# Attention on one core: a third row bank in the denominators' bank, four weight slots, negative maxima on VectorE, the joined sum after the next scores

**Trace summary.** How to read it: one execution, slowest core, us unless ns; L and a number is a source line. 1 busy time by engine, 2 the same in 40 slices (tenths; PEclk the granted TensorE clock), 3 DMA queues, 4 the chain that set the end, 5 groups by cost and what they waited for, 6 DMA issues and landing times.

```text
span 5372.6 us, 46128 instructions
## 1 busy us (share of the span) xinstructions
PE 4270.7 (79%) x17066; PEld 1927.4 (36%) x17066; DVE 3697.6 (69%) x4928; ACT 2142.5 (40%) x2631; POOL 2007.1 (37%) x681
## 2 busy tenths in 40 slices
PE   5688966889668886688866889668886698866988
PEld 2244422443224432244322443224432244322443
DVE  6765777657776568765687656876568675686756
ACT  4233442335424354243542435424354242542435
POOL 3531535415344053440534505445054350443504
PEclk7799976999779997799977999779997799977999
DMA  0021100210002100022000220001200112001120
GB/s 37 1 56 24 25 8 0 56 33 16 8 6 51 42 7 8 9 48 46 3 8 9 48 48 1 8 16 40 48 1 8 25 31 47 1 8 24 25 47 9
DMA packets 62963, 125.86 MB, mean 23 GB/s; under 512 B 18825, under 2 KB 21001, under 8 KB 62482
## 3 DMA queue, kind: packets, MB, share of 16 engines
q1 hardware_dynamic: 62738, 122.91, 9.8%
HBM read 12.23 MB, written 8.39 MB: 4 GB/s over the span
## 4 chain that ended last, share of the span: by engine, by line
PE 48%; DVE 29%; issue 10%; ACT 6%; SPq 3%; POOL 2%; DMA 2%; DVEq 0%; ACTq 0%; POOLq 0%
DVE mx L954 10%; PE PS L1279 9%; PE PS L1321 8%; PE PS L1116 7%; PE PS L1369 6%; DVE work L846 3%; DVE work L848 3%; PE PS L1175 3%; PE PS L1213 3%; ACT PT L624 3%; PE PS L1401 2%; PE PS L1091 2%; PE PS L1330 2%; SPq L290 2%; POOL work L392 1%
## 5 line engine op out<-in xcount | busy, mean ns | idle before, releaser
L954 DVE TENSOR_REDUCE mx<-PS 128x1 f32<-128x512 f32 x2048 | 1337.2, 686 | 430.5 <-PE PS L1279 426.3
L624 ACT ACTIVATE PT<-PS 128x1024 f32<-128x1024 f32 x1024 | 1005.7, 1022 | 692.3 <-PE PS L1369 665.3
L1279 PE MATMUL PS<-KS,QS 96*128 96x512 f32 x2048 | 901.7, 483 | 188.2 <-DMA KS<-piece 84.6
L408 POOL TENSOR_TENSOR piece<-PT 128x2048 f32<-128x2048 f32 x48 | 219.9, 4581 | 2068.1 <-ACT PT L624 2068.1
L408 POOL TENSOR_TENSOR piece<-piece,PT 128x2048 f32<-128x2048 f32 x192 | 877.6, 4571 | 59.3 <-ACT PT L624 48.0
L388 POOL TENSOR_TENSOR work<-work,Crep 128x1024 f32<-128x1024 f32 x256 | 616.3, 2409 | 392.6 <-DVE work L846 192.7
L1369 PE MATMUL PS<-QS,KS 98*128 98x512 f32 x2048 | 680.7, 424 | 46.3 <-DMA QS<-nm 23.2
L1279 PEld LDWEIGHTS PS<-KS,QS 96*128 96x128 f32 x2048 | 379.7, 198 | 807.9 <-DVE mx L954 564.7
L1213 PE MATMUL PS<-dstk,sel 128*128 128x512 f32 (+1 forms) x640 | 317.1, 570 | 322.3 <-DVE work L848 132.8
L1321 PE MATMUL PS<-PT,Vt 128*32 128x512 f32 x4096 | 548.0, 607 | 27.4 <-ACT PT L624 27.4
L542 ACT ACTIVATE PS<-PS,Aneg 128x1024 f32<-128x1024 f32 x256 | 278.3, 1087 | 628.4 <-PE PS L1213 597.8
(11 more groups left out here) (203 smaller groups left out, 5201.2 us busy)
## 6 DMA issues: line engine op xcount, KB each, us to landing
QS<-piece SPq DMA_DIRECT2D x384, 128.0 KB, 2.4
KS<-piece SPq DMA_DIRECT2D x384, 128.0 KB, 2.4
xin<-x SPq DMA_DIRECT2D x8, 1024.0 KB
out<-xr SPq DMA_DIRECT2D x8, 1024.0 KB, 4.0
W<-wpack SPq DMA_DIRECT2D x2, 1024.0 KB
QS<-nm SPq DMA_DIRECT2D x128, 8.0 KB, 1.9
W<-wpack SPq DMA_DIRECT2D x1, 576.0 KB
W<-wpack SPq DMA_DIRECT2D x2, 256.0 KB
```

Of the source, the lines that this page charges most:

```text
L408: pool.tensor_tensor(total, first, PT[:, i % 3, :, :], ALU.add).then_inc(sum_pool.sem, 1)
L624: act.activation(PT[:, i % 3, 2 * pr:2 * pr + 2, :], PS[:, 2 + 2 * pr:4 + 2 * pr, :], ACT.Exp, scale=SCALE).then_inc(p_sb.sem, 1)
L954: dve.tensor_reduce(mx[:, at, cc:cc + 1], PS[:, row_slot(n, cc), :], AX.X, ALU.max).then_inc(r_max.sem, 1)
L1279: pe.matmul(PS[:, row_slot(n, cc), :], QS[0:kd, c, h, q * P:q * P + P], KS[0:kd, h, cc * N:cc * N + N], start=True, stop=True).then_inc(r_ ...
```

**Old kernel.**

| | us |
|---|---|
| median of 3 runs | 5378.12 (5370.28 to 5383.60) |
| profiled execution, its own time | 5374.35 |
| profiled execution, span | 5372.6 |
| TensorE matmul busy | 4270.7 (79%) |
| VectorE busy | 3697.6 (69%) |
| ScalarE busy | 2142.5 (40%) |
| GpSimd busy | 2007.1 (37%) |

**Computes.**

```python
x = x + _L0_conv_ref(_gn(x), ...)          # state-space block
x = x + _L1_conv_ref(_gn(x), ...)          # attention
x = x + _L2_conv_ref(_gn(x), ...)          # dilated convolutions
x = x + _L3_conv_ref(_gn(x), ...)          # attention, with channel norms

# inside _L1_conv_ref (and in the same way _L3_conv_ref)
scores = jnp.einsum('bthe,bThe->bhtT', q, k) / jnp.sqrt(jnp.float32(EMB))
attn = jax.nn.softmax(scores, axis=-1)
out = jnp.einsum('bhtT,bThe->bthe', attn, v)
```

**Modification.**

- Row scores of phases 1 to 3: after the first five halves, in banks 6 and 7, the others take turns in banks 1, 7 and 6. The sixth half waits for the reciprocal of the phase before, since bank 1 holds the denominators till then. In the first rows of an attention four banks are taken one half at a time.
- `PT` has four slots; the logarithm of the denominators is written over bank 1, and `lr` has one row.
- GpSimd adds key steps 0 to 5, and the denominators of steps 6 and 7 are formed directly (steps 4 and 7 before).
- VectorE forms both parts of the negative maxima; ScalarE formed the first one before.
- The joined sum of a phase stands behind the first scores of the next phase, and the reciprocals behind that step's exponentials; the normalization stands at the first row maximum of key step 1.

```diff
--- before.py
+++ after.py
@@ -52,10 +52,13 @@
 HALF_ROWS = (5, 4, 4, 4, 5, 5, 5, 0)
 TURN_AT = 7
 AHEAD = 3
-NORM_AT = 4
+NORM_AT = (1, 0)
+FIRST_ROWS = 5
+ROW_RING = (1, 7, 6)
+PT_RING = 4
 PHASE_ROWS = sum(HALF_ROWS) // NC
 
-POOL_SUMS = (0, 1, 2, 3, 5, 6)
+POOL_SUMS = (0, 1, 2, 3, 4, 5)
 DVE_SUMS = (0, 1, 2, 3, 4, 5, 6)
 SMALL_U = 1.0 / 128
 
...
-            PT = so("PT", [P, 3, GH, N])
+            PT = so("PT", [P, PT_RING, GH, N])
...
-            lr = so("lr", [P, 2, N])
+            lr = so("lr", [P, N])
...
@@ -592,39 +595,29 @@
                     act.activation(Vt[:, 4 * q:4 * q + 4, :].rearrange("p k c -> p (k c)"),
                                    PS[:, 2 * q:2 * q + 2, :].rearrange("p a n -> p (a n)"), ACT.Copy).then_inc(v_sb.sem, 1)
 
-                def neg_max(ph):
-                    n = PHASES * a + ph
-                    act.wait_ge(*mt_ps(b, n + 1))
-                    if ph >= 1:
-                        act.wait_ge(*nm_in(b, 32 * n))
-                    act.activation(nm[:, 0, :], PS[0:PHASE_ROWS, 6, 0:P], ACT.Copy, scale=-1.0).then_inc(nm_head.sem, 1)
-
                 def reciprocals(j):
 
                     act.wait_ge(*pv_ps(b, (j + 1) * KT))
-                    act.activation(lr[:, 0, :], PS[:, 1, :], ACT.Ln).then_inc(den_ln.sem, 1)
+                    act.activation(PS[:, 1, :], PS[:, 1, :], ACT.Ln).then_inc(den_ln.sem, 1)
                     act.wait_ge(*den_ln(b, j + 1))
                     if j % PHASES >= 1:
                         act.wait_ge(*o_raw(b, j))
-                    act.activation(lr[:, 1, :], lr[:, 0, :], ACT.Exp, scale=-1.0).then_inc(den_rc.sem, 1)
-
-                neg_max(0)
+                    act.activation(lr[:, :], PS[:, 1, :], ACT.Exp, scale=-1.0).then_inc(den_rc.sem, 1)
+
                 for ph in range(PHASES):
                     for kt in range(KT):
                         i = key_step(a, ph, kt)
-                        if kt == 0 and ph >= 1:
-                            reciprocals(PHASES * a + ph - 1)
-                        if i % (PHASES * KT) >= 3:
-                            act.wait_ge(*pv_ps(b, i - 2))
-                            done = summed(a, *divmod(i % (PHASES * KT) - 3, KT))
+                        if i % (PHASES * KT) >= PT_RING:
+                            act.wait_ge(*pv_ps(b, i - PT_RING + 1))
+                            done = summed(a, *divmod(i % (PHASES * KT) - PT_RING, KT))
                             if done:
                                 act.wait_ge(*(sum_pool, sum_dve)[done[0]](b, done[1]))
                         for pr in range(2):
                             act.wait_ge(*s_ps(b, 2 * i + pr + 1))
-                            act.activation(PT[:, i % 3, 2 * pr:2 * pr + 2, :], PS[:, 2 + 2 * pr:4 + 2 * pr, :],
+                            act.activation(PT[:, i % PT_RING, 2 * pr:2 * pr + 2, :], PS[:, 2 + 2 * pr:4 + 2 * pr, :],
                                            ACT.Exp, scale=SCALE).then_inc(p_sb.sem, 1)
-                        if kt == TURN_AT and ph < PHASES - 1:
-                            neg_max(ph + 1)
+                        if kt == 0 and ph >= 1:
+                            reciprocals(PHASES * a + ph - 1)
                 reciprocals(PHASES * a + PHASES - 1)
 
             def block2(b):
@@ -961,7 +954,12 @@
                         dve.tensor_reduce(mboth[:, :], mx[:, :, :], AX.X, ALU.max).then_inc(m_both.sem, 1)
 
                 def neg_max(ph):
-                    dve.wait_ge(*nm_head(b, PHASES * a + ph + 1))
+                    n = PHASES * a + ph
+                    dve.wait_ge(*mt_ps(b, n + 1))
+                    if ph >= 1:
+                        dve.wait_ge(*nm_in(b, 32 * n))
+                    dve.tensor_scalar(nm[:, 0, :], PS[0:PHASE_ROWS, 6, 0:P], -1.0, None, ALU.mult).then_inc(nm_head.sem, 1)
+                    dve.wait_ge(*nm_head(b, n + 1))
                     dve.scalar_tensor_tensor(out=nm[:, 1, :], in0=PS[0:PHASE_ROWS, 6, 0:P], scalar=-1.0,
                                              in1=nm[:, 0, :].bitcast(F32), op0=ALU.mult,
                                              op1=ALU.subtract).then_inc(nm_rest.sem, 1)
@@ -989,7 +987,7 @@
                         if kt == TURN_AT:
                             neg_max(ph + 1)
                         for k in range(HALF_ROWS[kt]):
-                            if kt == 0 and k == NORM_AT and ph >= 1:
+                            if (kt, k) == NORM_AT and ph >= 1:
                                 normalize(ph - 1)
                             row_max(*divmod(n, NC))
                             n += 1
@@ -1273,9 +1271,13 @@
                     if c == 0 and q == 0 and cc == 0:
                         pe.wait_ge(*stackedq[g][j](b, (a + 1) * 48))
                         pe.wait_ge(*stackedk[g][j](b, (a + 1) * 48))
-                    ahead = 2 if ph == 0 else 1
-                    if n % PHASE_ROWS >= ahead:
-                        pe.wait_ge(*r_max(b, halves(a, n - ahead, cc) + 1))
+                    at = NC * (n % PHASE_ROWS) + cc
+                    ahead = 2 * NC if ph == 0 else NC if at < FIRST_ROWS else len(ROW_RING)
+                    if ph > 0 and at == FIRST_ROWS:
+                        if ph > 1:
+                            pe.wait_ge(*den_rc(b, PHASES * a + ph - 1))
+                    elif at >= ahead:
+                        pe.wait_ge(*r_max(b, halves(a, n, cc) - ahead + 1))
                     pe.matmul(PS[:, row_slot(n, cc), :], QS[0:kd, c, h, q * P:q * P + P], KS[0:kd, h, cc * N:cc * N + N],
                               start=True, stop=True).then_inc(r_ps.sem, 1)
 
@@ -1307,39 +1309,46 @@
                 pe.wait_ge(*v_sb(b, 2 * a + 2))
                 pe.wait_ge(*ones_in(b, 16))
 
-                def values(i, between, turn=None):
-
+                def place(i):
                     ph, kt = divmod(i % (PHASES * KT), KT)
+                    sums = POOL_SUMS if ph < PHASES - 1 else DVE_SUMS
+                    return ph, kt, [k for k in range(KT) if k not in sums]
+
+                def values(i):
+
+                    ph, kt, direct = place(i)
                     g = ph // NC
-                    sums = POOL_SUMS if ph < PHASES - 1 else DVE_SUMS
-                    direct = [k for k in range(KT) if k not in sums]
                     pe.wait_ge(*p_sb(b, 2 * i + 2))
                     if kt == 0 and ph > 0:
                         pe.wait_ge(*o_raw(b, i // KT))
                     for j in range(GH):
                         h = GH * g + j
-                        ins = pe.matmul(PS[32 * j:32 * j + 32, 0, :], Vt[:, kt, DH * h:DH * h + DH], PT[:, i % 3, j, :],
+                        ins = pe.matmul(PS[32 * j:32 * j + 32, 0, :], Vt[:, kt, DH * h:DH * h + DH], PT[:, i % PT_RING, j, :],
                                         start=(kt == 0), stop=(kt == KT - 1), skip_group_check=True)
                     if kt not in direct:
                         ins.then_inc(pv_ps.sem, 1)
-                    between(1 if kt in direct else 2)
-                    if turn is not None:
-                        turn_max(turn)
-                    if kt in direct:
-                        for j in range(GH):
-                            ins = pe.matmul(PS[32 * j:32 * j + 32, 1, :], ones32[:, :], PT[:, i % 3, j, :],
-                                            start=(kt == direct[0]), stop=False, skip_group_check=True)
-                        if kt == KT - 1:
-                            between(1)
-
-                            if ph < PHASES - 1:
-                                pe.wait_ge(*sum_pool(b, pool_sums(a, ph, len(POOL_SUMS) - 1)))
-                            else:
-                                pe.wait_ge(*sum_dve(b, dve_sums(a, len(DVE_SUMS) - 1)))
-                            for j in range(GH):
-                                ins = pe.matmul(PS[32 * j:32 * j + 32, 1, :], ones32[:, :], acc[:, ph % 2, j, :],
-                                                start=False, stop=True, skip_group_check=True)
+
+                def denominators(i):
+
+                    ph, kt, direct = place(i)
+                    if kt not in direct:
+                        return
+                    for j in range(GH):
+                        ins = pe.matmul(PS[32 * j:32 * j + 32, 1, :], ones32[:, :], PT[:, i % PT_RING, j, :],
+                                        start=(kt == direct[0]), stop=False, skip_group_check=True)
+                    if kt < KT - 1:
                         ins.then_inc(pv_ps.sem, 1)
+
+                def joined_sum(ph):
+
+                    if ph < PHASES - 1:
+                        pe.wait_ge(*sum_pool(b, pool_sums(a, ph, len(POOL_SUMS) - 1)))
+                    else:
+                        pe.wait_ge(*sum_dve(b, dve_sums(a, len(DVE_SUMS) - 1)))
+                    for j in range(GH):
+                        ins = pe.matmul(PS[32 * j:32 * j + 32, 1, :], ones32[:, :], acc[:, ph % 2, j, :],
```

(32 more changed lines are left out.)

**Predicted.** TensorE was taken to bound the phases with row scores; 2.4 us of its waits plus 0.8 at the turn, over 48 phases, give 154 us, less 13 in fourth phases: 5378 to 5237 us. Predicted 5235, range 5165 to 5320.

**Outcome.** The kernel now needs 3.5% less time.

| | before | after |
|---|---|---|
| median, us | 5375.02 (4 runs, 5370.28 to 5383.60) | 5192.33 (4 runs, 5189.85 to 5195.53) |
| span of the profiled execution, us | 5372.6 | 5193.8 |
| TensorE matmul busy, us | 4270.7 | 4154.5 |
| VectorE busy, us | 3697.6 | 3659.1 |

The ratio is 0.9653, 95% interval 0.9642 to 0.9665: 3.5% faster, 183 us.

The account below looks back on a forecast made before the run.

Parts of the forecast that it names:

- the prediction's sum: Whole kernel: 48 phases at 3.2 us give 154 us, fourth phases lose 13 us; 5378 - 154 + 13 = 5237 us.
- TensorE bounds the phases, and only its waits are to be won: First three phases of each attention: TensorE works 30.80 of 33.0 us; its waits go, 2.4 us a phase, not 5.
- 0.3 us in each key step with four row scores, 0.5 in each with five, 2.4 us a phase: Key steps of a phase: the third bank saves 0.3 us in three steps and 0.5 in three others, 2.4 us.
- The turn to the next phase gains 0.8 us net: Turn of a phase, 9.13 us: moved ones matmuls and earlier scores gain; the reciprocal wait returns about 0.9; net 0.8 us.
- The joined sum of the denominators behind the next scores lets the scores start sooner: Turn of a phase: the joined sum follows the next scores, so scores start sooner; part of the net 0.8 us.
- GpSimd's additions, 22.9 us, fit the shorter phase, barely: GpSimd in each phase: its five additions, 22.9 us, still fit a phase of 29.5 us, barely.
- The 29.5 us that it gave the shorter phase: Phase length after the change, as the prediction took it when fitting GpSimd's five additions of 22.9 us.
- All 48 phases with row scores gain alike, 3.2 us: First three phases of each attention: 2.4 + 0.8 = 3.2 us each, 154 us over 48 phases.
- the fourth phase loses 0.8 us to the later normalization: Fourth phase of each attention, without row scores: normalizing later costs 0.8 us, 16 times, 13 us.
- The case that the prediction gave for a slower kernel: Reciprocal wait and GpSimd's later sum each stall TensorE 2 us a phase against 2.4 saved; about 5440 us; slower 0.08.

**Why the prediction was right, and where its steps were too small.**

The main cause of the measured gain of 183 us (5375.02 to 5192.33 us) is the third bank for the row scores. Taken out again, with all else of the change left in, it cost 154 us (5346.75 us); put alone into the kernel before, it gave 132 us (5378.49 to 5246.72 us). With two banks TensorE had to wait for VectorE to read the first of three row scores before it could form the third: VectorE's row maxima held 18.8% of one phase's path, and 2.4% with three banks. The way and the mechanism were forecast; the size, 141 us by the prediction's sum, was too small.

1. *TensorE bounds the phases, and only its waits are to be won, not the 5 us of VectorE's gaps.* Right. A middle phase fell from 32.97 to 28.83 us, and in one such phase TensorE's matmul records cover 28.20 of 28.70 us. With VectorE's row maxima cut to half their columns, 7.6 us less work a phase, the phase fell by another 0.56 us only, so a faster VectorE is worth little more. In the trace of the kernel before, a gap of 0.73 us came back on VectorE in the key steps. The Trainium skill, page Perfetto Trace Analysis, section Identifying Performance Opportunities, says that such consistent bubbles on the engine that should be saturated can mean too little SBUF or PSUM for the next tile; the trace agrees on the cause (a third bank removed most of the wait), though the regular gap stood on VectorE, and the engine to be saturated was TensorE, whose waits were shorter.

2. *0.3 us in each key step with four row scores, 0.5 in each with five, 2.4 us a phase.* The first was right (3.40 to 3.06 us), the second too small: 4.10 us with two banks, 3.40 us with three. The prediction read the 0.55 us wait at the third row score and left out what a restart adds: from the first of three row scores to the scores behind them TensorE took 1.62 us with two banks and 0.80 us with three. Matmuls in a row start 0.23 us apart though the record of each is 0.50 us long, so the third could have started 0.27 us before the second's record ends, where the idle time begins to count: 0.55 + 0.27 = 0.82 us. The same shows in the sums: idle time fell by 1.7 us a phase only (33.00 - 30.80 to 28.70 - 28.20), while the phase fell by over 4, as the records of the same work overlap more. Over the key steps of a phase, 32.97 - 9.13 = 23.84 us became 28.83 - 8.85 = 19.98 us; less the block of ones matmuls (for the denominators) that moved to the turn (0.9 to 1.0 us), 2.9 us were won, not 2.4.

3. *The turn to the next phase gains 0.8 us net, with 0.9 us given back to the sixth row score's wait for the reciprocal.* Too small as well: from the transposition of the maxima to the next phase's first values 9.13 us became 8.85 us with one ones block more in it, which makes some 1.2 us, and the wait for the reciprocal was 0.43 us.

4. *The joined sum of the denominators behind the next scores lets the scores start sooner; GpSimd's additions, 22.9 us, fit the shorter phase, barely.* Right in direction, and the weakest argued step. The 29.5 us that it gave the shorter phase are 29.8 by its own terms (33.0 - 3.2), and the phase became 28.83. It fitted by the new place alone: GpSimd's last addition ended at 1251.17 us, 0.9 us after the first scores of the next phase had started (1250.27) and 0.9 us before the joined sum did (1252.10). With the joined sum ahead of the scores again, and the reciprocals and the normalization in their old places with it, the kernel took 5252.48 us, 60 us more: TensorE waited 0.86 us in a middle phase and 1.56 us in the fourth for GpSimd's last addition, the path ran through GpSimd for 46.7% of a phase, and in 14 of 16 fourth phases the granted clock fell to 1.2 GHz after these waits, which makes about half of the 60 us. The sum held no term for either. The fourth slot of weights belongs to the same: with three slots the kernel took 5217.45 us, 25 us more, since the exponentials of the last key step waited for GpSimd to free a slot. With the joined sum ahead of the scores, the fourth slot and VectorE's negative maxima together were worth nothing (5252.48 us with them, 5246.72 us without).

5. *All 48 phases with row scores gain alike, 3.2 us, and the fourth phase loses 0.8 us to the later normalization.* Nearly so, with the gain too small: the first phase gained 3.65 us, the second and third 4.14 and 4.16 us, and the fourth lost 0.74 us (26.68 to 27.42), as its values waited 1.2 us for the normalization in all 16 attentions. The first gained less, as no joined sum stands before it: with the joined sum put back it was no longer (29.06 against 29.18 us), while the middle phases lost 0.65 us. An attention gained 11.2 us, where the sum had 3 x 3.2 - 0.8 = 8.8 us; times 16 that is 179 us of the 183, where 141 were forecast.

The case that the prediction gave for a slower kernel, 2 us a phase lost to the reciprocal and 2 to GpSimd against 2.4 saved, would by these terms be about 5455 us and not 5440; the wait for the reciprocal was 0.43 us, and no wait for GpSimd showed. What VectorE's negative maxima are worth once the joined sum has moved was not measured by itself.

**What to carry to other kernels.**

Here the bounding engine formed runs of three tiles before it turned to other work, and it needed three buffers for them: a faster reader did not replace the missing one (on the same kernel VectorE reading half of each tile, 0.42 us in place of 0.69, gave 2.0 us a middle phase, 32.97 to 30.95, the third bank alone 3.5, to 29.45). Price such a gain by the bounding engine's own restarts, not by the gaps of the engine that shows them, and not by its idle time alone. And when a phase gets shorter, look at which side engine now finishes late: here the shorter phase put GpSimd's sum on the path, and the order of one block and one more slot decided over 60 and 25 us. Look at the granted clock of each phase too, since a wait on TensorE cost more than its own length where the clock fell behind it. Take a phase's length between points on the bounding engine: by VectorE's points the fourth phase seemed to lose nothing.

**What the runs showed of the hardware.**

VectorE's row maxima of 128x512 start 0.60 us apart when the next score stands ready, though a single one is 0.69 us long: with three banks five in a row started at 1237.68, 1238.29, 1238.89, 1239.49 and 1240.09 us. With two banks they started at 1267.52, 1268.13, 1268.81, 1269.50 and 1270.20 us, 0.61 us apart while two scores stood ready and 0.68 to 0.70 us after that. This fits the exchange of the two banks with TensorE (the third score's matmul, started at 1268.27 us when the first bank had been read, is 0.50 us long, and the third maximum starts at 1268.81), though the timeline shows VectorE as busy without a gap there. A maximum over 256 columns took 0.42 us where 512 took 0.69.

TensorE's granted clock fell from 2.4 to 1.2 GHz inside a phase after TensorE had been busy 2.96 of 5.80 us, and stayed up where it had been busy 4.20; in the kernel with the joined sum ahead of the scores a fourth phase with such a fall took 29.96 to 31.58 us, one without 28.47 us. The idle stretch alone does not settle it: two of the 16 fourth phases kept the upper level, one of them after 2.98 busy us of 5.80.
